# Masks of the attention layers on VectorE, sums of layer 0 copied by VectorE, with a new order of the work

## The diff under test

`edges0` (graphs 2 and 3) and `pads` (all graphs) move from GpSimd to VectorE with the same operation; `sums_out` of layer 0 moves from ScalarE to VectorE, that of layer 1 stays. All four engines get new orders, and TensorE's calls new banks. The sets of calls are otherwise the same. The orders' first parts are shown.

```diff
--- before.py
+++ after.py
@@ TensorE, start of the order @@
-            spread(0, 1, 0, name="B"); spread(0, 0, 0, name="E"); project(0, 0, name="F"); project(0, 1, name="C")
-            spread(0, 1, 1, name="C"); spread(0, 0, 1, name="F"); project(0, 2, name="G"); project(0, 3, name="D")
-            turn_scores(0, 3, 0, name="A"); turn_scores(0, 2, 0, name="B"); spread(0, 1, 2, name="G")
-            spread(0, 0, 2, name="D"); turn_scores(0, 1, 0, name="C"); turn_scores(0, 0, 0, name="E")
-            spread(0, 0, 3, name="H"); spread(0, 1, 3, name="A"); turn_scores(0, 1, 1, name="G")
-            aggregate(0, 0, name="D"); turn_scores(0, 3, 1, name="E"); turn_scores(0, 0, 1, name="F")
-            back01(0, 0, name="H"); turn_scores(0, 2, 1, name="C"); turn_scores(0, 2, 2, name="A")
-            turn_scores(0, 0, 2, name="E"); aggregate(0, 1, name="G"); turn_x1(0, name="F")
-            turn_scores(0, 1, 2, name="D"); back01(0, 1, name="C"); project(1, 0, name="H")
-            turn_scores(0, 3, 2, name="F"); turn_scores(0, 1, 3, name="G"); spread(1, 0, 0, name="B")
-            turn_scores(0, 0, 3, name="H"); spread(1, 1, 0, name="D"); aggregate(0, 2, name="F"); turn_x1(1, name="B")
...
+            spread(0, 1, 0, name="F"); spread(0, 0, 0, name="A"); project(0, 0, name="H"); project(0, 1, name="E")
+            project(0, 2, name="D"); spread(0, 0, 1, name="C"); project(0, 3, name="A"); spread(0, 1, 1, name="B")
+            turn_scores(0, 3, 0, name="G"); spread(0, 0, 2, name="H"); turn_scores(0, 2, 0, name="C")
+            turn_scores(0, 0, 0, name="E"); turn_scores(0, 1, 0, name="A"); spread(0, 1, 2, name="D")
+            spread(0, 1, 3, name="B"); spread(0, 0, 3, name="E"); turn_scores(0, 1, 1, name="H")
+            aggregate(0, 0, name="A"); turn_scores(0, 0, 1, name="C"); turn_scores(0, 2, 1, name="G")
+            back01(0, 0, name="E"); turn_scores(0, 3, 1, name="D"); turn_scores(0, 3, 2, name="F")
+            turn_scores(0, 0, 2, name="C"); aggregate(0, 1, name="D"); turn_scores(0, 2, 2, name="H")
+            turn_x1(0, name="B"); back01(0, 1, name="E"); project(1, 0, name="D"); turn_scores(0, 1, 2, name="B")
+            spread(1, 0, 0, name="A"); turn_scores(0, 0, 3, name="H"); turn_scores(0, 1, 3, name="D")
+            spread(1, 1, 0, name="G"); aggregate(0, 2, name="C"); turn_scores(0, 2, 3, name="D")
...
@@ ScalarE @@
-            exps(0, 3, 0); leaky(0, 0, 1); exps(0, 1, 0); exps(0, 2, 0); exps(0, 0, 0); leaky(0, 1, 1); leaky(0, 0, 2)
-            sums_out(0, 0); leaky(0, 1, 2); exps(0, 1, 1); exps(0, 3, 1); exps(0, 0, 1); exps(0, 2, 1); leaky(0, 0, 3)
-            exps(0, 2, 2); sums_out(0, 1); copy_x1T(0); leaky(0, 1, 3); copy_he(1, 0); exps(0, 0, 2); exps(0, 1, 2)
-            exps(0, 3, 2); exps(0, 0, 3); exps(0, 1, 3); leaky(1, 0, 0); copy_x1T(1); sums_out(0, 2); exps(0, 2, 3)
-            copy_he(1, 1); exps(0, 3, 3); exps(1, 1, 0); leaky(1, 1, 0); sums_out(0, 3); leaky(1, 0, 1); copy_x1T(2)
...
+            leaky(0, 0, 1); exps(0, 3, 0); exps(0, 0, 0); exps(0, 2, 0); exps(0, 1, 0); leaky(0, 0, 2); leaky(0, 1, 1)
+            leaky(0, 1, 2); exps(0, 1, 1); exps(0, 0, 1); exps(0, 2, 1); exps(0, 3, 1); leaky(0, 0, 3); exps(0, 3, 2)
+            leaky(0, 1, 3); copy_x1T(0); exps(0, 2, 2); copy_he(1, 0); exps(0, 1, 2); exps(0, 0, 2); exps(0, 0, 3)
+            exps(0, 1, 3); leaky(1, 0, 0); copy_x1T(1); exps(1, 1, 0); exps(0, 3, 3); copy_he(1, 1); exps(0, 2, 3)
+            leaky(1, 1, 0); split_bias(); exps(1, 0, 0); copy_x1T(2); leaky(1, 0, 1); copy_he(1, 2); exps(1, 2, 0)
+            exps(1, 3, 0); leaky(1, 1, 1); leaky(1, 1, 2); sums_out(1, 0); copy_x1T(3); exps(1, 1, 1); exps(1, 3, 1)
...
@@ GpSimd @@
-            def edges0(g):
-
-                gp.wait_ge(sem(f"adj_loaded_{g}"), 16)
-                gp.tensor_scalar(edge0[g][:], adj_sb[g][:], 0.0, NEG, ALU.is_le, ALU.mult).then_inc(sem("l0_pool_edge"), 1)
-
-            def pads(g):
-
-                if g == 0:
-                    for t in range(NT):
-                        gp.wait_ge(sem(f"adj_loaded_0_t{t}"), 16)
-                else:
-                    gp.wait_ge(sem(f"adj_loaded_{g}"), 16)
-                gp.tensor_scalar(pad[g][:], adj_sb[g][:], EPS, NEG, ALU.is_le, ALU.mult).then_inc(sem("l1_pad"), 1)
 
...
-            constants(2); constants(0); constants(1); pads(0); constants(3); edges0(2); edges0(3); set_up(); pads(1)
-            pads(2); pads(3); extend1(); root(0, 0); shift(0, 0, 3); shift(0, 1, 3); root(0, 1); add_bias1(0)
-            add_bias1(1); split_weights(0); root(0, 2); split_weights(1); shift(1, 0, 1); root(0, 3); shift(1, 1, 1)
-            add_bias1(2); split_weights(2); sum_weights(); root(1, 0); split_weights(3); shift(1, 1, 3)
-            shift(1, 0, 3); root(1, 1); distance_factors(0); h1_zero(0); h1_zero(1); low_sums(); root(1, 2)
-            add_bias1(3); distance_factors(1); h1_zero(2); x2_bias(0); root(1, 3); x2_bias(1); h1_zero(3); x2_bias(2)
-            distance_factors(2); distance_factors(3); x2_bias(3); root(2, 0); root(2, 1); root(2, 2); root(2, 3, t=0)
-            root(2, 3, t=1); root(3, 0); root(3, 1); root(3, 2)
+            constants(0); constants(3); constants(1); set_up(); constants(2); extend1(); split_weights(0); root(0, 0)
+            shift(0, 0, 3); split_weights(1); shift(0, 1, 3); root(0, 1); split_weights(2); root(0, 2); sum_weights()
+            shift(1, 0, 1); root(0, 3); shift(1, 1, 1); add_bias1(0); split_weights(3); root(1, 0); add_bias1(1)
+            add_bias1(2); h1_zero(0); shift(1, 1, 3); shift(1, 0, 3); root(1, 1); distance_factors(0); h1_zero(1)
+            low_sums(); h1_zero(2); root(1, 2); add_bias1(3); distance_factors(1); root(1, 3); h1_zero(3); x2_bias(0)
+            x2_bias(1); distance_factors(2); x2_bias(2); distance_factors(3); x2_bias(3); root(2, 0); root(2, 1)
@@ VectorE @@
+            def pads(g):
+
+                if g == 0:
+                    for t in range(NT):
+                        dve.wait_ge(sem(f"adj_loaded_0_t{t}"), 16)
+                else:
+                    dve.wait_ge(sem(f"adj_loaded_{g}"), 16)
+                dve.tensor_scalar(pad[g][:], adj_sb[g][:], EPS, NEG, ALU.is_le, ALU.mult).then_inc(sem("l1_pad"), 1)
+
             def edges1(g):
 
                 if g == 0:
                     dve.wait_ge(sem("consts"), 16)
-                dve.wait_ge(*layer_edge(0, g))
+                dve.wait_ge(sem("l0_edge"), g + 1)
                 dve.wait_ge(sem("l1_pad"), g + 1)
                 flat = lambda v: v[:].rearrange("p t n -> p (t n)")
                 dve.scalar_tensor_tensor(flat(edge1[g]), flat(adj_sb[g]), c("we"), flat(pad[g]), ALU.mult, ALU.add)\
                     .then_inc(sem("l1_edge"), 1)
 
-            def layer_edge(a, g):
-
-                return (sem("l0_pool_edge"), g - 1) if a == 0 and g > 1 else (sem(f"l{a}_edge"), g + 1)
-
             def maxima(a, hp, g, t=None):
 
                 dve.wait_ge(sem(f"l{a}_spread_p{hp}"), g + 1)
                 if t == 0:
                     dve.wait_ge(sem("l0_first_edge"), 1)
                 else:
-                    dve.wait_ge(*layer_edge(a, g))
+                    dve.wait_ge(sem(f"l{a}_edge"), g + 1)
                 src = place[f"spread{a}{hp}", g, None]
                 for i in tiles_of(t):
                     for h in range(PAIR):
@@ ... @@
                                   brel[32:33, :].bitcast(F32).rearrange("o (t d) -> o t d", t=NT), ALU.subtract)\
                     .then_inc(sem("brel_parts"), 1)
 
+            def sums_out(a, g):
+
+                dve.wait_ge(sem(f"l{a}_agg_full"), g + 1)
+                dve.tensor_copy(aggT[g], place[f"agg{a}", g, None][:]).then_inc(sem(f"l{a}_agg"), 1)
+
             def divide(a, g):
 
                 rden, o = small[a][g][:, 3, :], place[f"o{a}", g, None]
@@ ... @@
                 normalised(3, g, y3[g], y_out[g], t=t).then_inc(sem("l3_last_out"), 1)
 
             dve.memset(ones[:], 1.0).then_inc(sem("setup_ones"), 1)
-            extend0(1); first_edges(t=0); extend0(0); maxima(0, 1, 0, t=0); maxima(0, 0, 0, t=0); first_edges(t=1)
-            maxima(0, 1, 0, t=1); edges0(1); maxima(0, 0, 0, t=1); floors(0, 0); maxima(0, 1, 1); maxima(0, 0, 1)
-            floors(0, 1); maxima(0, 1, 2); maxima(0, 0, 2); maxima(0, 0, 3); maxima(0, 1, 3); edges1(0); edges1(1)
-            edges1(2); floors(0, 2); floors(0, 3); finish0(0); extend1(); norm0(0); edges1(3); round_weights(0)
-            round_weights(1); finish0(1); maxima(1, 0, 0); norm0(1); maxima(1, 1, 0); floors(1, 0); round_weights(2)
-            finish0(2); maxima(1, 0, 1); norm0(2); maxima(1, 1, 1); floors(1, 1); finish0(3); round_weights(3)
-            maxima(1, 1, 2); norm0(3); maxima(1, 0, 2); floors(1, 2); finish1(0); maxima(1, 1, 3); maxima(1, 0, 3)
...
+            extend0(1); first_edges(t=0); maxima(0, 1, 0, t=0); extend0(0); maxima(0, 0, 0, t=0); first_edges(t=1)
```

(106 more changed lines are left out.)

11 lines of the change are left out of this document (removed).

## The computation

```python
# layer 0
h = x @ W                                  # 4 heads of 32
e = e_i[:, :, :, None] + e_j[:, :, None, :]
e = where(e > 0, e, 0.2 * e)
e = where(adj > 0, e, NEG_INF)
out = softmax(e, -1) @ h
# layer 1
scores = leaky_relu(s_left + s_right + adjacency * we, 0.2)
scores = scores + NEG * (adjacency <= 1e-05)
agg = softmax(scores) @ h
out = leaky_relu(node_features + agg + bias, 0.5)
# layer 2: two convolutions (1 tap, 17 taps) along the nodes, a dense message
#   exp(-dist) * mask @ relu(x @ w_msg), and a GRU gate over both
# layer 3: x + relu((adj @ LN(x)) @ W_rel + b_rel + LN(x) @ W_root)
```

## Where the time went without the edit

| what | value |
|---|---|
| median of 3 runs | 124.97 us (124.84 to 125.18) |
| the profiled execution's own time | 124.82 us |
| its span, slowest core (core 6) | 122.7 us |
| spans of the other cores | 121.3 to 122.2 us |
| mean granted TensorE clock, by core | 0.988 to 1.000 |
| busy of the span: TensorE, VectorE, ScalarE, GpSimd | 92%, 79%, 70%, 64% |
| the chain that ended last, by engine | TensorE 33%, GpSimd 29%, VectorE 15%, DMA 8%, issue 6% |

### One profiled run, no edit

How to read it: one execution, slowest core, us unless ns; L and a number is a source line. 1 busy time by engine, 2 the same in 40 slices (tenths; PEclk the granted TensorE clock), 3 DMA queues, 4 the chain that set the end, 5 groups by cost and what they waited for, 6 DMA issues and landing times.

```text
span 122.1 us, 3161 instructions; the slowest of 8 cores (121.3 to 122.7 us)
## 1 busy us (share of the span) xinstructions
PE 113.2 (93%) x1040; PEld 101.2 (83%) x1040; DVE 96.0 (79%) x362; ACT 85.8 (70%) x207; POOL 78.5 (64%) x176
## 2 busy tenths in 40 slices
PE   6986999999979999999999999999999999999930
PEld 6976996969667886967686899989999999999920
DVE  0189999978899999899889997675179876689881
ACT  4126999999996998999997506169444337498891
...
DMA packets 4447, 6.61 MB, mean 54 GB/s; under 512 B 848, under 2 KB 3280, under 8 KB 4304
## 3 DMA queue, kind: packets, MB, share of 16 engines
...
## 4 chain that ended last, share of the span: by engine, by line
PE 30%; POOL 28%; DVE 25%; issue 6%; ACT 1%; POOLq 0%; DVEq 0%
POOL area L873 10%; DVE area L1068 9%; POOL stat L903 5%; PE bank_H L439 4%; POOL w_lo L810 3%; PE bank_H L448 3%; PE bank_H L440 3%; POOL w_raw L818 3%; PE bank_D L460 2%; DVE x L1028 2%; DVE stat L1019 2%; POOL stat L902 2%; DVE area L1140 1%; DVE adj L1050 1%; DVE small L1084 1%
## 5 line engine op out<-in xcount | busy, mean ns | idle before, releaser
L612 ACT ACTIVATE area<-area,he 128x256 f32<-128x256 f32 x64 | 27.2, 503 | 1.5 <-DVE small L1068 1.5
L873 POOL TENSOR_SCALAR area<-area,small 128x256 f32<-128x256 f32 x24 | 12.7, 545 | 1.2 <-DVE small L1085 0.9
L893 POOL TENSOR_SCALAR stat<-stat 128x2 f32<-128x2 f32 x3 | 0.9, 307 | 17.8 <-DVE stat L1022 17.8
L851 POOL TENSOR_SCALAR adjT<-adj 128x512 f32<-128x512 f32 x4 | 8.2, 2052 | 3.4 <-DMA adj<-in_adj 3.2
L810 POOL TENSOR_TENSOR w_lo<-w_raw,w_hi 128x256 fp32r<-128x256 f32 x13 | 9.1, 733 | 0.0
L439 PE MATMUL bank_H<-stream_hi,w_lo 128*128 128x256 f32 x34 | 8.8, 293 | 0.2 <-DVE x L1028 0.2
L903 POOL TENSOR_TENSOR stat<-stat,mhalf 128x2 f32<-128x2 f32 x11 | 7.9, 718 | 0.9
L440 PE MATMUL bank_H<-stream_hi,w_hi 128*128 128x256 f32 x34 | 8.5, 283 | 0.0
L902 POOL TENSOR_SCALAR stat<-stat 128x2 f32<-128x2 f32 x11 | 2.4, 220 | 7.0 <-DVE stat L1022 6.4
L439 PEld LDWEIGHTS bank_H<-stream_hi,w_lo 128*128 128x128 f32 x34 | 6.4, 189 | 0.4 <-issue 0.4
L440 PEld LDWEIGHTS bank_H<-stream_hi,w_hi 128*128 128x128 f32 x34 | 6.4, 189 | 0.0
...
## 6 DMA issues: line engine op xcount, KB each, us to landing
...
```

Source lines behind the costliest of these rows:

```text
L612: last = act.activation(low[g][:, hp, t, h, :], sc[g][:, hp, t, h, :], ACT.Prelu, bias=he[g][:, t, at:at + 1], alpha=SLOPE)
L851: gp.tensor_scalar(pad[g][:], adj_sb[g][:], EPS, NEG, ALU.is_le, ALU.mult).then_inc(sem("l1_pad"), 1)
L873: last = gp.tensor_scalar(low[g][:, hp, t, h, :], low[g][:, hp, t, h, :], 1.0, small[a][g][:, 2, at:at + 1], ALU.mult, ALU.add)
```

## Expected

TensorE and VectorE were taken to run close together from 10 to 70 us. A gain of 1.5 to 2 us less 1.3 us of unfitted VectorE work gave about 0.4 us: 124.6 us, 122.9 to 126.7 us 8 times in 10.

## Timing with the edit

New time over old: 0.9895, so faster.

The kernel after took 123.68 us (median of 4 runs, 123.60 to 123.95) against 125.00 us: 0.9895 of the time before, with a 95% interval of 0.9871 to 0.9920. Of the profiled execution (123.6 us) the slowest core spans 121.6 us; the granted clock lay at 0.987 to 1.000 on the eight cores, as before.

The account below looks back on a forecast made before the run.

Parts of the forecast that it names:

- The floors no longer stand behind pads, which should close most of TensorE's 1.33 us: TensorE's gap at 20 to 25 us, ended by graph 2's floors, mostly closes; with the freed later stages, 1.5 to 2 us.
- VectorE pays 4.9 us, of which 1.3 us doesn't fit into idle gaps: Before 70 us VectorE takes six masks (2.5 us) and four copies (2.4 us); 1.3 us of it delays the filters.
- The later stages find ScalarE and GpSimd free sooner: Layer 1's later stages find both engines free earlier; together with graph 2's floors this gains 1.5 to 2 us.
- VectorE becomes the limit before 70 us, about 127 us: Half of the added 4.9 us lands ahead of layer-1 scores and filters; slower by over 0.3% had chance 0.39.
- The stage behind 105 us should hardly move: The stage behind 105 us keeps GpSimd's order, so its time should hardly change.

## Review

### Why the prediction had the direction right and the size wrong

The forecast was 124.6 us, 0.4 us faster; measured were 123.68 us, 1.3 us faster. The time lies in the range, and the gain is three times the one forecast. The chances given were 0.43 for faster and 0.39 for slower, so the direction was close to a guess.

**The main cause.** The kernel before lost time to VectorE's floors, for which TensorE waits. At 36 us two of them, of 128x8 elements, took 1.39 us instead of 0.34 us because GpSimd's weight split ran beside them, and on every core TensorE idled 0.59 to 0.75 us there. At 24 us TensorE waited for the floors of graph 2, which VectorE computed behind three combined masks; this cost 1.33 us on the slowest core and 0 to 0.32 us on the others. The new order removes both. That they carry the gain inside the cores' spans is shown in the old kernel: with the split held back alone the slowest core's span fell by 0.7 us (time 0.9955), with the floors ahead of the masks alone by 0.3 us (time 0.9997), and with both by 0.95 us; the time was then 124.24 us, 0.9916 (0.9886 to 0.9946). The whole change takes 0.8 us off the span, and its time is 0.9895 (0.9871 to 0.9920).

**What the moves do.** With the new order and banks and neither move, both waits are gone too, but the kernel took 0.9983 (0.9957 to 1.0008): TensorE waits 1.3 us for VectorE, which waits 3.1 us for a root that GpSimd reaches late, behind the pads and a weight split. With only the masks and pads back on GpSimd it took 125.50 us, 1.0033, VectorE waiting 2.4 us for that root; with the root put ahead of the split, 0.9946. With only the copies of the sums back on ScalarE it took 0.9977, TensorE waiting 0.7 us for one of them. So the moves don't bring the gain by themselves; they keep the new order from making new waits.

**What no trace shows.** Of 1.4 us between the averages, 0.6 us lies outside the cores' spans: the time exceeds the slowest core's span by 2.6 us before and by 2.0 us after. It goes with the new order: the six kernels measured with it have 1.9 to 2.1 us, the five with the old order 2.6 to 2.9 us. No run tells which part of the order does it.

**"The floors no longer stand behind pads, which should close most of TensorE's 1.33 us": it closed, and was overpriced.** The 1.33 us was read on the slowest core, where the constants, and so the pads, came latest. In the old kernel this edit alone gave 0.9997 (0.9965 to 1.0028).

**"VectorE pays 4.9 us, of which 1.3 us doesn't fit into idle gaps": this term of the sum was mis-sized.** The payment itself was right in size, 5.2 us measured (a copy took 0.68 us, not 0.60). What the sum lacked was an entry on the other side. On the slowest cores VectorE's floors took 5.6 us before and 2.6 us after, its subtractions of the convolution's streams 3.1 and 1.9 us. With the new order alone they are as short, 2.7 and 1.9 us. So VectorE's busy time between 10 and 70 us rose by 1.8 us (55.0 to 56.8 us), not by 4.9 us, and the last gate began 1.4 us earlier, not later. A sign of it was in the trace before: one of the two operations of the floors averaged 404 ns where its shortest took 166 ns, and the chain of waits held one of 0.65 us.

The Trainium skill, "SBUF — State Buffer", section "Who interferes with whom", says that a VectorE instruction with two SBUF inputs contends with a GpSimd instruction that reads SBUF, and that the later one is blocked for the whole of the other. The runs agree: the split's pieces take 0.70 us each, the floors beside them 0.74 and 0.65 us, and with the split held back 0.17 us each.

**"The later stages find ScalarE and GpSimd free sooner": borne out in the new order.** The two late arrivals told above, of GpSimd's root and of ScalarE's copy, are what it removes; its price as such was not measured.

**The way to the slower side, "VectorE becomes the limit before 70 us, about 127 us", is real.** Both moves in the old order took 130.41 us (1.0427): TensorE waited 2.2 us for the floors behind the added work and 1.4 us for a copy, and on three of eight cores its granted clock then fell to 0.50. In the new order the floors of graph 2 stand ahead of all combined masks and of two of the four pads, and TensorE waits for neither.

**"The stage behind 105 us should hardly move": nearly.** From the last gate to the end the slowest cores take 15.2 and 15.5 us; over all cores it is 0.2 to 0.7 us longer, as much as the whole gain that was forecast.

What stays open: the 0.6 us outside the spans; how much of the gain comes from the banks, which no run changed alone; what a third wait is worth, of 0.2 to 0.9 us between 10 and 20 us, which is nearly gone after the change; and why the kernel with masks on GpSimd and the root first lost 0.7% when one of its splits was held back.
